# A longer TensorE and longer handoffs in the simulation that fixes the order of all engines

### What does this kernel compute?

```python
# layer 0, per image
xp = x @ w_in + b_in
h = gelu(batch_norm(depthwise_conv_3x3(x)))
offset, mask = h @ w_off + b_off, softmax(h @ w_msk + b_msk)      # 4 groups, 9 taps
y = sum_over_taps(mask * bilinear_sample(xp, grid + offset)) @ w_out + b_out   # gathers
x = x + gamma1 * layer_norm(y)
x = x + gamma2 * layer_norm(gelu(x @ w_fc1 + b_fc1) @ w_fc2 + b_fc2)
# layer 1, t = the 3136 tokens of an image
f, g = ln(t) @ W1[:C], ln(t) @ W1[C:]
scores[i, j] = tanh(f[i] + g[j] + b1) @ w2 + b2                   # 16 channels, j < i only
t = t + (exp(scores) * flag / sum) @ ln(t)
probs = softmax(ln(t) @ gate_w.T, over tokens); top 8 tokens of each expert
t = t + scatter_add(expert_mlp(weighted sum of the 8 tokens) * probs)
```

### Which lines change?

The delay that the simulation puts between a step and a step of another engine that needs it goes from 0.1 to 0.3 us. Every TensorE step lasts 1.25 times as long in it; the durations themselves move to a function of their own, unchanged. No instruction of a step is altered, but the order of the steps on every engine is computed anew, in the loop, before it and after it. One increment is added: where VectorE's last weights step of the last image is no longer in the part after the loop, the semaphore that releases SyncE's first late load is incremented with that image's first sampling step.

```diff
@@ -205,7 +205,8 @@
 READY = 1.3
 SHARE = (1.75, 8, 33)
 CHAIN_BEGIN = 0.8
-HANDOFF = 0.1
+HANDOFF = .3
+TENSOR_STRETCH = 1.25
 DMA_US = 2.3
 TABLE_US = 1.3
 GATHER_US = 1.25
@@ -242,6 +243,8 @@
 
 def lasts(engine, step):
     what = step[0]
+    if engine == "pe":
+        return TENSOR_STRETCH * tensor_lasts(step)
     if (engine, what) in LASTS:
         return LASTS[engine, what]
     if engine == "sp":
@@ -252,13 +255,20 @@
     w = chunk_width(tiles)
     if what == "unit":
         return w * .00079 + .19
-    if what == "score":
-        return w * .0018 + .1
     if what == "exp":
         return w * .00079 + .25
+    return .14 * len(tiles[4 * step[3]:4 * step[3] + 4]) + .2
+
+
+def tensor_lasts(step):
+    what = step[0]
+    if ("pe", what) in LASTS:
+        return LASTS["pe", what]
+    tiles = chunks_of(step[1])[step[2]]
+    if what == "score":
+        return chunk_width(tiles) * .0018 + .1
     q = step[3]
-    turned, summed = len(tiles[4 * q:4 * q + 4]), len(tiles[4 * q - 4:4 * q]) if q else 0
-    return .15 * turned + .32 * summed + .1 if engine == "pe" else .14 * turned + .2
+    return .15 * len(tiles[4 * q:4 * q + 4]) + .32 * (len(tiles[4 * q - 4:4 * q]) if q else 0) + .1
@@ -1386,6 +1396,8 @@
                     if isinstance(n, int) and n == images - 1 and i == NBAND - 1:
                         v.sem_inc(front_over, 1)
                 elif what == "sample":
+                    if isinstance(n, int) and n == images - 1 and i == 0 and (n, ("weights", NBAND - 1)) not in lasts_["dve"]:
+                        v.sem_inc(front_over, 1)
```

### Where does the old version spend its time?

The page is one execution under the profiler, slowest core; times in us unless marked ns, Lnnn a source line. Parts: engine busy times, 40 slices in busy tenths (PEclk is TensorE's granted clock), DMA queues, the critical chain, the costliest instruction groups (busy, mean ns, idle before and its releaser), DMA issues.

```text
span 9439.7 us, 152204 instructions
## 1 busy us (share of the span) xinstructions
PE 6149.7 (65%) x45113; PEld 3233.8 (34%) x45113; DVE 6056.2 (64%) x17780; ACT 6742.0 (71%) x8224; POOL 6828.2 (72%) x7060
## 2 busy tenths in 40 slices
PE   5456775577755776567755677567775577656786
PEld 3233333333333333333333333333333333333444
DVE  6666666666676666666676666666666666776642
ACT  1368983699747995579946898369974799657890
POOL 5777777777777777777777777777777777777720
PEclk7778987888878898789977898778887898778896
DMA  2222222222222222222222222222222222334435
GB/s 86 77 70 58 57 66 76 68 57 58 69 76 64 57 60 72 76 59 57 64 70 76 58 57 66 76 68 58 58 69 76 63 58 72 102 90 141 140 104 190
DMA packets 453939, 712.05 MB, mean 75 GB/s; under 512 B 146576, under 2 KB 261136, under 8 KB 451472
## 3 DMA queue, kind: packets, MB, share of 16 engines
q0 software_dynamic: 225792, 462.87, 18.9%
q1 hardware_dynamic: 227312, 239.24, 8.1%
HBM read 595.58 MB, written 105.96 MB: 74 GB/s over the span
## 4 chain that ended last, share of the span: by engine, by line
POOL 65%; issue 21%; ACT 5%; DVE 3%; PE 2%; DMA 2%; DVEq 1%; SPq 0%; POOLq 0%; ACTq 0%
POOL pool_mem L1215 65%; ACT tanh L1705 4%; DVEq L1234 1%; DVE pool_mem L1399 1%; DVE y L1402 1%; DMA pool_mem<-in_weight 0%; PE side_ps L1985 0%; PE value_ps L1902 0%; DMA pool_mem<-patches_odd,pool_mem 0%; PE score_ps L1873 0%; DMA pool_mem<-patches_even,pool_mem 0%; DVE newton L1268 0%; ACT expo L1715 0%; DMA expert_d<-pool_mem 0%; DVE rstd L1270 0%
## 5 line engine op out<-in xcount | busy, mean ns | idle before, releaser
L1705 ACT ACTIVATE tanh<-key_rep,query 128x896 f32<-128x896 f32 (+7 forms) x6400 | 5517.0, 951 | 1389.2 <-DVEq L1234 1246.6
L1215 POOL DMA_INDIRECT pool_mem<-patches_even,pool_mem x3528 | 3410.3, 967 | 1145.9 <-issue 1072.4
L1215 POOL DMA_INDIRECT pool_mem<-patches_odd,pool_mem x3528 | 3417.7, 969 | 1075.2 <-issue 1072.7
L1873 PE MATMUL score_ps<-tanh,score_w 128*32 128x512 f32 (+3 forms) x24320 | 2868.8, 583 | 1086.3 <-ACT tanh L1705 1066.4
L1399 DVE TENSOR_TENSOR pool_mem<-pool_mem 128x384 f32<-128x384 f32 x2352 | 1140.9, 555 | 844.8 <-DMA pool_mem<-patches_even,pool_mem 455.2
L1873 PEld LDWEIGHTS score_ps<-tanh,score_w 128*32 128x32 f32 x24320 | 717.3, 117 | 2703.0 <-ACT tanh L1705 1400.7
L1402 DVE TENSOR_REDUCE y<-pool_mem 128x64 f32<-128x2304 f32 x392 | 1000.9, 2553 | 30.2 <-issue 0.9
L1902 PE MATMUL value_ps<-values,expoT 128*128 128x129 f32 (+1 forms) x5200 | 874.5, 316 | 16.0 <-DVE expoT L1468 10.9
L1902 PEld LDWEIGHTS value_ps<-values,expoT 128*128 128x128 f32 (+1 forms) x5200 | 771.6, 220 | 92.9 <-issue 59.4
L1774 PE MATMUL chain_ps<-ident,values 128*128 128x128 f32 (+1 forms) x200 | 81.0, 405 | 931.2 <-DVE values L1431 930.5
L1268 DVE SCALAR_TENSOR_TENSOR newton<-rstd,newton 128x1 f32<-128x1 f32 (+1 forms) x2403 | 530.3, 221 | 196.2 <-issue 18.3
(11 more groups left out here) (166 smaller groups left out, 6110.7 us busy)
## 6 DMA issues: line engine op xcount, KB each, us to landing
pool_mem<-in_weight SPq DMA_DIRECT2D x64, 1024.0 KB, 8.0
pool_mem<-patches_even,pool_mem POOLq DMA_INDIRECT x3528
pool_mem<-patches_odd,pool_mem POOLq DMA_INDIRECT x3528
patches_even<-pool_mem SPq DMA_DIRECT2D x104, 256.0 KB, 2.0
patches_odd<-pool_mem SPq DMA_DIRECT2D x104, 256.0 KB
pool_mem<-in_x SPq DMA_DIRECT2D x56, 224.0 KB
x_tok<-in_x SPq DMA_DIRECT2D x192, 64.0 KB
x_d<-x SPq DMA_DIRECT2D x192, 64.0 KB
```

Source lines behind the costliest of these rows:

```text
L1215: pool.indirect_dma_start(gathered[:, b, j * 4 * CG:(j + 1) * 4 * CG], None, patches_flat[int(odd)], bass.IndirectOffsetOnAxis(ap=index[:, ...
L1705: nc.scalar.activation(tanh[:, TANH_AT[ui][0]:TANH_AT[ui][1]], key_rep[:, lo:lo + w], ACT.Tanh, bias=query[:, col:col + 1]).then_inc(tanh_ ...
L1873: last = mm(score_ps[32 * col:32 * col + 32, ci % 2, lo:hi], score_w[:, place], tanh[:, TANH_AT[ui][0] + lo:TANH_AT[ui][0] + hi], start=pl ...
```

### How long did it take before?

| what | value |
| --- | --- |
| median of 3 runs (lowest, highest) | 9441.53 us (9440.55, 9445.93) |
| profiled execution: its time, its span | 9441.48 us, 9439.7 us |
| busy: PE, DVE, ACT, POOL | 65%, 64%, 71%, 72% |
| mean granted clock of TensorE | 0.831 of 2.4 GHz |
| POOL gathers (two groups of 3528), mean of one | 967 ns and 969 ns |
| ScalarE tanh, 6400 of them, mean of one | 951 ns |
| TensorE score matmuls, 24320 of them, busy | 2868.8 us |

### What was expected?

POOL was taken to bound the kernel until the last gather, with the start left unchanged and 12 us recovered from ScalarE's idle time: 9441 - 12 = 9429 us, range 9390 to 9465.

### Faster or slower?

Run time went up by 1.9%.

The changed kernel takes 9625.29 us (median of 8 runs, 9620.0 to 9628.41) against 9443.93 us for the kernel before (8 runs on the same chip): 181.4 us or 1.92% slower, ratio 1.0192, 95% interval 1.018 to 1.0203. The profiled execution has a span of 9624.6 us, 184.9 us more than before.

A forecast was written before the change was run, and what follows sets the result against it.

The forecast's parts named there:

- POOL bounds the kernel until the last gather: First to last gather: POOL never idles for another engine; busy time and waits add up to 9049.3 us.
- a new order can only starve the gathers: Up to the last gather: reordering cannot make gathers faster; about 8978 of 9441 us stay if the order is no worse.
- what can move is the start and the 390 us after the last gather: Both ends of the kernel: only the first 71 us, left unchanged in the estimate, and the last 390 us can move.
- bring the chains of the last blocks forward and win 12 us: Last image: earlier chains recover part of ScalarE's 72 us idle from 8600 to 9000 us, estimated at 12 us.
- The idle time that the prediction wanted to recover: ScalarE late in the last image: 49 us idle from 8600 to 8800 and 23 us from 8800 to 9000.
- the strongest way to the other side: Last blocks: chain steps behind scores delay keys, the 23 us idle doubles, about 9470 us; slower by over 0.2%: chance 0.20.
- some late loads: End of the kernel: loads following the doubled ScalarE idle time in the slower case of about 9470 us; no separate size.

### Why was the prediction wrong, and what made the kernel slower?

The main cause: the order of the part after the loop, made by a simulation whose TensorE steps last a quarter longer. Late in the last image, where the attention is longest and the routing and the experts of the other images come on top, that simulation runs short of TensorE time. The order that comes out puts more of the last image's attention, and more of the combining of the other images, behind the gathers, and the chip follows that order although its own TensorE is not that slow. With both new constants in that part alone the kernel took 9575.65 us, 136.6 us more than the kernel before; the whole change cost 181.4 us. With the new constants in the loop and the part before it, and the old ones in the part after it, the kernel took 9491.98 us, 53.0 us more than before: the attention lags further behind the gathers in the loop, and the last image does not quite make it up. In all parts, the longer TensorE alone cost 132.0 us and the longer handoff alone 21.9 us. No run had TensorE a quarter longer in the part after the loop without the longer handoff. In the scheduler's own result the handoff is the smaller share there too: the attention ends 172 us behind the last gather with the old constants, 285 us with the longer TensorE and 302 us with both.

The numbers that the scheduler works with: its TensorE steps of one image add up to 774 us, and those of the routing, the experts and the combining that it adds to the last image to 236 us: 1010 us, in a simulated period of 1102.5 us that the gathers set. With a quarter more it is 1262 us, and more must come after the gathers. In the trace before, TensorE was busy for 726.9 us in an image of the loop (4559 to 5679 us) and for 755.7 us during the last image's gathers (7920 to 9049 us); busy time leaves out weight loads that nothing hides, so it is a lower bound, but the table was not below it.

The sum alone is not the account, since with steps 0.8 times as long time was won although 1010 us fit already. Where in the image the work stands counts. In the scheduler's result TensorE is busy for 75% of the time up to the last gather with the old constants and for 83% with the new ones in the part after the loop, but for 88% and 98% of the last quarter of it. Ordered without the steps of the routing, the experts and the combining, the attention would end 148 us behind the last gather with the old constants and 169 us with the new ones, instead of 172 and 302 us. So in the simulation it takes both, the longer steps and the added work. These figures are the scheduler's; no run took the TensorE work out of the last image.

How much later the attention ends on the chip follows the simulated order closely: with TensorE steps 0.8 times as long in the part after the loop, as before, 1.1 times as long in that part, with the new constants in that part, and with the whole change, the simulated attention ends 143, 172, 210, 302 and 352 us behind the last gather; measured 174.6, 187.1, 207.9, 289.3 and 324.5 us. The times have the same order (9388.93 us for 0.8 times, 9458.75 us for 1.1 times, in that part alone; the kernel before took 9445.09 us beside them). That the cause is the order of that part and the length of its TensorE steps is shown by these runs; that a TensorE short of time in the simulation is why is argued from the scheduler's figures.

What single waits are worth stays open. TensorE's waits at steps on the PSUM buffer that the routing, the experts and the logits share went from 23.7 to 111.3 us from 8400 to 9060 us, and the waits of tanh for scores from 18.2 to 84.6 us. But of the 106 us by which ScalarE idled longer in that stretch, only some 31 us coincide in the trace with TensorE standing at such a step, and some 59 us with TensorE at work: more of the loss lies in what TensorE was given to do first than in its standing still.

The steps of the prediction, one by one:

- That POOL bounds the kernel until the last gather and that a new order can only starve the gathers: right in the bound. After the first gather POOL had no wait over 0.3 us, even where the keys of a block in the loop came 110 instead of 40 us after its last gather. The last gather moved by 23.0 us all the same: 3.4 us of it is the wait for the first gather, and 19.7 us are longer gathers, for which the prediction had left no room. The Trainium skill's page "Perfetto Trace Analysis", section "Identifying the Most-Contended Engine", takes the occupancy of GpSimd as a fair measure of how close it is to its roofline. Here the measured 71 to 72% stood for an engine whose gaps were all 0.3 us or less from its first gather to its last, and its waits told that.
- That what can move is the start and the 390 us after the last gather: right as to the place; 161.9 of the 184.9 us of the trace came there, and the start moved 3.4 us. But the prediction put the loop's new order at nothing, as long as the gathers keep their pace. The lag that it leaves to the last image cost 53.0 us with the new constants in the loop and the part before it.
- That an order which expects a slower TensorE may bring the chains of the last blocks forward and win 12 us: this step failed, in its sign. The longer TensorE and handoff moved the keys of the last image's block 22 from 57 to 130 us behind its gathers, and the attention's end from 187.1 to 324.5 us behind the last gather. With TensorE steps 0.8 times as long in the part after the loop the other direction won: ScalarE's idle time from 8800 to 9000 us fell from 23 to 3 us and the kernel took 9388.93 us. The idle time that the prediction wanted to recover was really there; the change widened it, and the prediction did not ask whether a longer TensorE still fits into the end of the last image beside the experts.
- That the strongest way to the other side was keys coming later, with the idle time from 8800 to 9000 us doubling, and 9470 us: the mechanism was near, the size was not. That idle time went from 23 to 72 us, the one of the stretch before from 49 to 80 us, and the combining that was left for the end goes with another 24.5 us, which the prediction had only as "some late loads", without a number.

### What carries over to other kernels?

Where a simulation sets a static order, its durations are not neutral when made "safer": add up each engine's simulated work in every stretch, the last one above all, since a sum over the whole image can fit where its last quarter does not; then compare with the trace's busy time. A lag between stages that costs nothing while another engine sets the pace is paid once, at the end (53.0 us here, after the last image had made up a part of it); so judge such an order by the time from the last step of the pacing engine to the end. The part after a loop deserves durations of its own: here an order made with shorter TensorE steps in that part alone was 0.6% faster than the kernel before.

### What did the runs show of the hardware?

The gathers were not equally long under all orders, though the gather instructions and their data were the same. POOL's busy time was 6820.8, 6824.8, 6828.2 and 6829.6 us in the four kernels with the loop of before, 6834.5 us with the longer TensorE alone, 6839.8 us with the longer handoff alone, and 6846.0 and 6847.9 us in the two with the loop of the changed kernel, each from one profiled execution. From the kernel before to the changed one the mean of the two groups of gathers went from 967 and 969 ns to 970 and 971 ns; over 7056 gathers that is the 19.7 us by which POOL was busy longer. What in the other engines' order makes a gather longer was not tried.
